# Sixteen-head attention: joined side products, and another division of the last pair's row sums

## The edit

- Queries: one product of 128 columns (two heads of 64) in place of two products whose weights hold each head twice. ScalarE then makes four copies of 64x256 instead of one of 128x512, VectorE two subtractions instead of one; "Q1" stands 2.2 tiles earlier in the plan.
- Row sums of pairs 0 to 6: two products with 64 columns of ones against 256 columns of totals, so that each sum stands on the 64 rows of its head; two reciprocals of 128x128; the accumulated result is multiplied by them ("AN") before one joined output product, which is added to x once. "N" stands 2.45 tiles later.
- The last pair keeps the old form of row sums, but GpSimd adds only chunks 0 to 2; VectorE adds the others and forms the total ("TS"). Its two heads are projected by products with 64 rows of weights each into ps_w and ps_m[1] ("TO"), before the reciprocals are waited for.
- The stage before copies out wqk and wvo once instead of twice, and wvo is no longer zeroed.

```diff
-            timed += [(window - 3, q1), (window - 2.9, dict(kind="Q1D", **f)), (base - LEAD - 0.1, dict(kind="MF", **f)), (base - LEAD + 0.2, q2)]
+            timed += [(window - 5.2, q1), (window - 5.1, dict(kind="Q1D", **f)), (base - LEAD - 0.1, dict(kind="MF", **f)), (base - LEAD + 0.2, q2)]
...
-            timed += [(base + KT - 0.35, dict(kind="A", **f)), (base + KT + 3.2, dict(kind="N", **f)), (base + KT + 11.2, dict(kind="O", **f))]
+            timed.append((base + KT - 0.35, dict(kind="A", **f)))
+            if s < G - 1:
+                timed += [(base + KT + 5.65, dict(kind="N", **f)), (base + KT + 6.65, dict(kind="N2", **f)),
+                          (base + KT + 6.66, dict(kind="AN", **f)), (base + KT + 11.2, dict(kind="O", **f))]
+            else:
+                timed += [(base + after, dict(kind="TS", step=i, **f)) for i, after in enumerate((6.7, 6.8, 10.6, 10.65, 10.7))]
+                timed += [(base + KT + 1, dict(kind="TN", **f)), (base + KT + 2, dict(kind="TO", **f))]
...
 TensorE
+                elif k == "TO":
+                    pe.wait_ge(mf, at(op, "mf"))
+                    pe.wait_ge(ac, op["s"] + 1)
+                    for j in range(HG):
+                        part = slice(DC * j, DC * j + DC)
+                        for q in range(QT):
+                            r = nc.tensor.matmul((ps_w, ps_m[1])[j][:, q * D:(q + 1) * D], acc[part, op["par"], q * P:(q + 1) * P], wvo[part, op["s"], :], start=True, stop=True)
+                    r.then_inc(mj, 1)
...
-                        for j in range(HG):
-                            r = nc.tensor.matmul(ps_w[:, j * S:(j + 1) * S], wqk[:, op["s"] * HG + j, :, :].rearrange("p k c -> p (k c)"),
-                                                 g.xnT[:, 0, :], start=True, stop=True)
+                        heads = wqk[:, op["s"] * HG:(op["s"] + 1) * HG, :].rearrange("p j c -> p (j c)")
+                        r = nc.tensor.matmul(ps_w[:, 0:S], heads, g.xnT[:, 0, :], start=True, stop=True)
...
+                        for j in range(HG):
+                            r = nc.tensor.matmul(ps_w[DC * j:DC * j + DC, 0:S], g.ones[:, 0:DC], total[:, op["par"], j * S:(j + 1) * S],
+                                                 start=True, stop=True)
+                    elif k == "O":
+                        pe.wait_ge(normed, op["s"] + 1)
                         for q in range(QT):
-                            for j in range(HG):
-                                c0 = j * S + q * P
-                                r = nc.tensor.matmul(ps_w[:, q * HG + j:q * HG + j + 1], total[:, op["par"], c0:c0 + P], g.ones[:, 0:1], start=True, stop=True)
-                    elif k == "O":
-
-                        pe.wait_ge(ac, op["s"] + 1)
-                        for q in range(QT):
-                            r = nc.tensor.matmul(ps_w[:, q * HG * D:(q + 1) * HG * D], acc[:, op["par"], q * P:(q + 1) * P],
-                                                 wvo[:, op["s"], :, :].rearrange("p j d -> p (j d)"), start=True, stop=True)
+                            r = nc.tensor.matmul(ps_w[:, q * D:(q + 1) * D], acc[:, op["par"], q * P:(q + 1) * P],
+                                                 wvo[:, op["s"], :], start=True, stop=True)
...
 ScalarE
-                    nc.scalar.activation(q_a[:, op["par4"], :], ps_w[:, 0:N], ACT.Copy).then_inc(qc, 1)
+                    for j, half in ((0, 0), (1, 1), (0, 1), (1, 0)):
+                        nc.scalar.activation(q_a[DC * half:DC * half + DC, op["par4"], j * S:(j + 1) * S],
+                                             ps_w[DC * j:DC * j + DC, 0:S], ACT.Copy).then_inc(qc, 1)
...
 VectorE
+                        nc.vector.tensor_tensor(q_b[0:DC, op["par4"], j * S:(j + 1) * S], ps_w[DC * j:DC * j + DC, 0:S],
+                                                q_a[DC * j:DC * j + DC, op["par4"], j * S:(j + 1) * S], ALU.subtract).then_inc(mf, 1)
...
-                    nc.vector.reciprocal(rec[:, op["par"], :, :].rearrange("p q j -> p (q j)"), ps_w[:, 0:QT * HG]).then_inc(mf, 1)
+                    nc.vector.reciprocal(rec[:, op["par"], 0:P], ps_w[:, 0:P]).then_inc(inverted, 1)
+                elif k == "N2":
+                    nc.vector.reciprocal(rec[:, op["par"], P:S], ps_w[:, P:S]).then_inc(mf, 1)
+                elif k == "AN":
+                    dve.wait_ge(inverted, op["s"] + 1)
+                    dve.wait_ge(mf, at(op, "mf"))
+                    dve.wait_ge(ac, op["s"] + 1)
+                    nc.vector.tensor_tensor(acc[:, op["par"], :], acc[:, op["par"], :], rec[:, op["par"], :], ALU.mult).then_inc(normed, 1)
...
+                    nc.vector.tensor_tensor(g.xb[:, 0, :], ps_w[:, 0:S], g.xb[:, 0, :], ALU.add).then_inc(mf, 1)
+                elif k == "TS":
...
+                        r = nc.vector.tensor_tensor(other, chunk(3), chunk(4), ALU.add)
...
+                        r = nc.vector.tensor_tensor(mine, mine, other, ALU.add)
...
+                        r = nc.vector.tensor_tensor(mine, mine, chunk(5), ALU.add)
...
+                        r = nc.vector.tensor_tensor(mine[0:LAST, 0:N], mine[0:LAST, 0:N], chunk(6)[0:LAST, 0:N], ALU.add)
+                    else:
+                        r = nc.vector.tensor_tensor(total[:, op["par"], :], mine[:, 0:N], mine[:, N:2 * N], ALU.add)
+                    r.then_inc(tail_sum, 1)
...
 GpSimd
-                if op["kind"] == "PV" and op["chunk"] > 0:
+                if op["kind"] == "PV" and 0 < op["chunk"] < (NCH if op["s"] < G - 1 else 3):
...
 the stage before, ScalarE
-                    r = nc.scalar.activation(g.wqk[:, k * 8:(k + 1) * 8, :, :],
-                                             ps_t[k][:, :].rearrange("p (h c) -> p h c", c=DC)[:, :, None, :].broadcast_to([P, 8, 2, DC]),
+                    r = nc.scalar.activation(g.wqk[:, k * 8:(k + 1) * 8, :], ps_t[k][:, :].rearrange("p (h c) -> p h c", c=DC),
                                              ACT.Copy, scale=next_scale)
...
-                    for j in range(2):
-                        part = slice(j * DC, (j + 1) * DC)
-                        r = nc.scalar.activation(g.wvo[part, 4 * k:4 * k + 4, j, :], ps_q[k][part, :].rearrange("p (s d) -> p s d", d=D), ACT.Copy)
+                    r = nc.scalar.activation(g.wvo[:, 4 * k:4 * k + 4, :], ps_q[k][:, :].rearrange("p (s d) -> p s d", d=D), ACT.Copy)
```

More of the change, by code:

```diff
@@ L828, in emit @@
                             nc.gpsimd.memset(q16[:, n, :, :], 0.0).then_inc(zeroed, 1)
-                        if first:
-                            nc.gpsimd.memset(g.wvo[:, :, :, :], 0.0)
                 elif k == "KD":
@@ L1187, in folded_attention @@
         sum_w, total = sb("sum_w", [P, 2, 2 * N]), sb("total", [P, 2, N])
-        acc, rec = sb("acc", [P, 2, S]), sb("rec", [P, 2, QT, HG])
+        acc, rec = sb("acc", [P, 2, S]), sb("rec", [P, 2, S])
         warm = sb("warm", [P, 1])
@@ L1195, in folded_attention @@
         mj, mf, qc = sem("side"), sem("side_free"), sem("q_cast")
-        ac, xs, sp_ = sem("acc_out"), sem("x_added"), sem("summed")
+        ac, sp_ = sem("acc_out"), sem("summed")
+        inverted, normed, tail_sum, tail_added = sem("inverted"), sem("normed"), sem("tail_sum"), sem("tail_added")
         LEAD = 4.5
@@ L1212, in folded_attention @@
                 timed += [(base + 2 * k - 2, dict(kind="S", chunk=k, queries=q2, **f)), (base + after[k], dict(kind="PV", chunk=k, **f))]
-            timed += [(base + KT - 0.35, dict(kind="A", **f)), (base + KT + 3.2, dict(kind="N", **f)), (base + KT + 11.2, dict(kind="O", **f))]
+            timed.append((base + KT - 0.35, dict(kind="A", **f)))
[5 more added lines that the diff above has]
+                timed += [(base + KT + 1, dict(kind="TN", **f)), (base + KT + 2, dict(kind="TO", **f))]
         timed += [(KT * (1 + s) + 1, dict(kind="H", part=s)) for s in range(4)]
         incs = {"H": {}, "S": dict(qk=1, ex=1), "PV": dict(pv=1), "M": dict(mm=1, mr=1), "MF": dict(nm=1),
-                "Q1": dict(mj=1, mf=1, qc=1), "Q1D": {}, "Q2": dict(mj=1, mf=1), "A": dict(ac=1),
-                "N": dict(mj=1, mf=1), "O": dict(mj=1, mf=1, xs=QT * HG)}
-        plan = Plan(timed, incs, dict(qk=0, ex=SB, pv=PB, mm=0, mr=MB, nm=0, mj=0, mf=1, qc=0, ac=0, xs=0))
+                "Q1": dict(mj=1, mf=HG, qc=2 * HG), "Q1D": {}, "Q2": dict(mj=1, mf=1), "A": dict(ac=1),
+                "N": dict(mj=1), "N2": dict(mf=1), "AN": {}, "O": dict(mj=1, mf=1),
+                "TS": {}, "TN": dict(mj=1), "TO": dict(mj=1)}
+        plan = Plan(timed, incs, dict(qk=0, ex=SB, pv=PB, mm=0, mr=MB, nm=0, mj=0, mf=1, qc=0, ac=0))
         sides = {(op["kind"], op["s"]): op for op in plan.steps if op["kind"] in ("N", "O")}
@@ L1286, in emit @@
                         keep_busy()
+                elif k == "TN":
+                    pe.wait_ge(tail_sum, 5)
+                    pe.wait_ge(mr, at(op, "mr"))
+                    for q in range(QT):
+                        for j in range(HG):
```

(55 more changed lines are left out.)

## What the kernel has to compute

```python
# second attention: 256 queries of width 128 per core, 1601 context rows of width 64, 16 heads of 64
qh = (q @ Wq).reshape(B, N, 16, 64).transpose(0, 2, 1, 3)
kh = (kv @ Wk).reshape(B, M, 16, 64).transpose(0, 2, 1, 3)
vh = (kv @ Wv).reshape(B, M, 16, 64).transpose(0, 2, 1, 3)
scores = jnp.einsum('bhnd,bhmd->bhnm', qh, kh) * scale
attn = jax.nn.softmax(scores, axis=-1)
out = jnp.einsum('bhnm,bhmd->bhnd', attn, vh)
return out.transpose(0, 2, 1, 3).reshape(B, N, 1024) @ Wo + bo
```

## Where the time went without the edit

| what | us |
|---|---|
| time, median of 3 runs (545.52 to 546.74) | 546.55 |
| the profiled execution's own time | 546.26 |
| its span on the slowest core (8 cores: 537.2 to 544.4) | 544.4 |
| TensorE busy over the span | 476.6 |
| VectorE / ScalarE / GpSimd busy | 327.9 / 308.6 / 312.9 |
| the attention's first query product starts | 154.87 |
| its last addition to x ends | 319.80 |
| a VectorE reciprocal of 128x16 in the stage before | 0.25 |

### Its profile

The page is one execution under the profiler, slowest core; times in us unless marked ns, Lnnn a source line. Parts: engine busy times, 40 slices in busy tenths (PEclk is TensorE's granted clock), DMA queues, the critical chain, the costliest instruction groups (busy, mean ns, idle before and its releaser), DMA issues. The chain is left out here.

```text
span 544.4 us, 10541 instructions; the slowest of 8 cores (537.2 to 544.4 us)
## 1 busy us (share of the span) xinstructions
PE 476.6 (88%) x4056; PEld 276.7 (51%) x4056; DVE 327.9 (60%) x732; ACT 308.6 (57%) x496; POOL 312.9 (57%) x241
## 2 busy tenths in 40 slices
PE   6799999868878999999999778895978999998585
PEld 4445555527323555555555467643644555555363
DVE  5588888149658465656562047244736888881563
ACT  5677898733513454535444415334657778997453
POOL 3899588317001887788778900040538997992034
PEclk8899999965569999999999959696979999999688
DMA  6200032050010000000000000001020001320000
GB/s 144 88 3 2 22 82 79 8 121 2 0 40 0 1 1 1 1 0 2 1 0 2 1 12 1 1 2 42 1 55 9 2 3 44 85 84 25 1 1 10
DMA packets 10108, 13.34 MB, mean 25 GB/s; under 512 B 3382, under 2 KB 5569, under 8 KB 9931
## 3 DMA queue, kind: packets, MB, share of 16 engines
q1 hardware_dynamic: 9899, 12.27, 8.7%
q10 hardware_dynamic: 160, 0.41, 0.3%
HBM read 12.54 MB, written 0.13 MB: 23 GB/s over the span
## 5 line engine op out<-in xcount | busy, mean ns | idle before, releaser
L748 DVE TENSOR_REDUCE a_mx<-a_ps_m 128x1 f32<-128x512 f32 x192 | 122.6, 685 | 29.1 <-PE a_ps_m L507 28.2
L635 ACT ACTIVATE a_prob<-a_ps_s 128x1024 f32<-128x1024 f32 (+1 forms) x112 | 105.2, 960 | 23.4 <-PE a_ps_s L464 19.6
L1403 DVE TENSOR_REDUCE a_mx<-a_ps_m 128x1 f32<-128x400 f32 (+1 forms) x128 | 68.9, 570 | 41.0 <-PE a_ps_m L1283 39.7
L1346 ACT ACTIVATE a_prob<-a_ps_s 128x1024 f32<-128x1024 f32 (+1 forms) x56 | 53.5, 962 | 52.2 <-PE a_ps_s L1260 52.0
L1453 POOL TENSOR_TENSOR a_sum_w<-a_sum_w,a_prob 128x1024 f32<-128x1024 f32 x32 | 75.2, 2351 | 8.7 <-ACT a_prob L1346 5.0
L507 PE MATMUL a_ps_m<-a_k,a_q 128*128 128x512 f16 (+1 forms) x256 | 70.7, 339 | 0.5 <-DVE a_mx L748 0.5
L464 PE MATMUL a_ps_s<-a_q,a_k 128*128 128x512 f16 (+1 forms) x208 | 63.2, 381 | 1.3 <-ACT a_q L667 0.7
L484 PE MATMUL a_ps_o<-a_prob,a_v 128*9 128x128 f32 (+1 forms) x1664 | 54.5, 273 | 0.0
L484 PEld LDWEIGHTS a_ps_o<-a_prob,a_v 128*9 128x9 f32 (+1 forms) x1664 | 40.7, 90 | 16.6 <-issue 16.2
L1272 PE MATMUL a_ps_o<-a_prob,ctx_v 128*64 128x256 f32 (+1 forms) x416 | 48.7, 383 | 0.0
L1449 POOL TENSOR_TENSOR a_sum_w<-a_prob 128x1024 f32<-128x1024 f32 x8 | 18.8, 2345 | 46.9 <-ACT a_prob L1346 46.9
(11 more groups left out here) (387 smaller groups left out, 851.4 us busy)
## 6 DMA issues: line engine op xcount, KB each, us to landing
a_raw_w<-in_f_wg SPq DMA_DIRECT2D x7, 256.0 KB, 4.6
a_raw_w<-in_f_wu SPq DMA_DIRECT2D x7, 256.0 KB, 3.1
a_raw_w<-in_f_wd SPq DMA_DIRECT2D x7, 256.0 KB, 3.0
weights<-in_f_we SPq DMA_DIRECT2D x1, 512.0 KB
weights<-in_a_wq SPq DMA_DIRECT2D x1, 512.0 KB, 5.7
weights<-in_a_wo SPq DMA_DIRECT2D x1, 512.0 KB, 7.6
weights<-in_f_w SPq DMA_DIRECT2D x2, 256.0 KB, 2.8
ctx_v<-in_ctxV SPq DMA_DIRECT2D x1, 416.0 KB, 5.5
```

The costliest lines, as they stand in the source:

```text
L635: nc.scalar.activation(prob[0:n, m % PB, 0:width], op["slot"][0:n, 0:width], ACT.Exp).then_inc(ex, 1)
L748: nc.vector.reduce_max(mx[:, op["par"], op["j"], op["piece"]:op["piece"] + 1], bank[:, 0:n], AX.X).then_inc(mr, 1)
L1346: nc.scalar.activation(prob[0:n, m % PB, 0:width], ps_s[m % SB][0:n, 0:width], ACT.Exp).then_inc(ex, 1)
L1403: nc.vector.reduce_max(mx[:, op["q"], op["j"], op["piece"]:op["piece"] + 1], ps_m[(op["count"]["mm"] - 1) % MB][:, 0:n], AX.X).then_inc(mr, 1)
```

## On the chip

Change in run time: +2.2%.

The changed kernel takes 558.24 us (median of 4 runs, 555.95 to 560.54) against 546.03 us before (4 runs): ratio 1.0223, 95% interval 1.0184 to 1.0262. It is slower by about 12 us, where 14 us less were forecast. A kernel's time in this document is the median of all its executions, some of which fall in a slower state (up to 590.65 us for the kernel before); ratios and their intervals are taken from the fast ones alone.

A forecast was written before the change was run, and what follows sets the result against it. The prediction took TensorE to bound the attention between first and last head pair. From 546.5 us it took 7.5 us net for the pairs (about 9.5 less 2 given back) and 6.5 for the tail: 532.5 us, range 528 to 539.

The forecast's parts named there:

- TensorE sets the pair's length: Folded attention, first to last head pair: TensorE is the bound, busy 17.17 us of one pair's 17.40 us.
- the query product: Each pair's queries on TensorE: one joined product in place of two saves about 0.43 us.
- The work saved on TensorE: Three side products shrink in each pair: together 1.35 us a pair, about 9.5 us over seven periods.
- the output product: Each pair's output product on TensorE: falls to four passes of 128 columns, saving 0.32 us.
- the row sums: Each pair's row sums on TensorE: four passes of 64 output rows, 0.46 us, which is 0.6 us less.
- part is given back: Seven periods of head pairs: VectorE's larger reciprocals and ScalarE's four query copies take 2 us off the saving.
- strongest way to a slower end: Head pairs: reciprocals and copies holding the shared bank stall TensorE over 3.5 us a pair, near 549 us; slower 0.03.
- The reciprocals: VectorE, each pair: two of 128x128 at an estimated 0.9 us each, between maxima that TensorE's next products wait for.
- The tail: After the last exponential: VectorE takes additions, projections run into two banks without waiting for the reciprocal; saves 6.5 us.

## Review

### Why the prediction was wrong

The forecast was 532.5 us, 14 us faster; the kernel became 12 us slower, 558.24 us. Point by point:

- That TensorE sets the pair's length was right for the kernel before, though the 17.40 us that the forecast took for a pair was a stretch inside one; a middle pair took 18.12 us, with 17.83 us of TensorE. With the new query form and the tail's part alone, everything else in its old form and place, a pair fell from 18.12 to 17.70 us, the 0.43 us of the query product that was left out.
- The work saved on TensorE was somewhat over-sized, 1.35 us a pair. From one group's start to the next instruction, the query product fell from 0.86 to 0.43 us, the output product from 0.86 to 0.44 us, and the row sums only from 0.81 to 0.58 us, where 0.6 us less were forecast: 1.08 us in all.
- **The step that failed is "part is given back": 2 us in seven pairs.** It priced VectorE's new reciprocals and counted ScalarE's four query copies without a price of their own, and it took no account of where in the pair VectorE meets them. Given back was the whole saving and 16 us more.
- **The main cause of the slower kernel is the new place of the query step.** It was moved 2.2 tiles ahead, away from the 3.67 us of probabilities times values, beside which TensorE needs no maximum. There VectorE, which works in order, waits 0.9 to 1.6 us for the copies and subtracts for 0.87 us, while TensorE, whose products for the maxima have two banks, stands still for 1.5 to 2.2 us; then its clock is often granted at half. Seven pairs took 137.8 us in place of 121.7, with a mean clock of 0.93 in place of 1.00. Moving nothing but the query product and its copies two tiles further ahead, so that VectorE finds them nearly ready, brought the kernel from 558.24 to 546.89 us and the clock back to 1.00. With old row sums, the new query form took 142.3 us for seven pairs at the new place (570.53 us) and 119.2 us at the old one (542.07 us). In that pair of runs the place of the row sums moved too, but in both their reciprocal is one of 0.18 us; and where VectorE waited the same 0.89 us for the copies in both, TensorE lost 1.47 us at the new place and nothing at the old one. The query step was not moved back alone, with everything else as in the change.
- The lost clock costs about as much as the stalls. The three pairs whose mean clock was 0.77, 0.92 and 0.85 lost 12.3 of the 16.1 us (19.27, 21.23 and 22.72 us in place of 14.71, 18.13 and 18.12); the four that kept the full clock lost 3.8 us together. In all seven TensorE waited 11.9 us for maxima in place of 1.0, and at 0.93 of the clock over 137.7 us some 9.6 us of full-clock time are missing (0.07 times 137.7, an upper estimate, since TensorE could not have used all of it). The Trainium skill, TensorE: Matmul & The Clock Gate, section What's actually happening, says that "the default state is throttled, and activity releases the throttle"; the trace agrees as far as it goes: the clock fell right after 2.19 us without a product, but other pairs with a stall of 1.9 us kept it.
- The forecast's strongest way to a slower end, given a chance of 0.03, was that the reciprocals and the copies that hold the shared bank stall TensorE, near 549 us. It had the copies right, but not how: TensorE waited for maxima, which VectorE took late, and not for the bank. The reciprocals were priced well (0.9 us estimated, 0.95 us measured) and were not the cause: the change put them beside the long products, just where the queries had been, and there no wait for them was seen. With the old row sums and their short reciprocal, but the query step at its new place, the kernel was slower, 570.53 us. Put back in the open, with the query step at its old place, the new reciprocals gave back about 2.0 us a middle pair, and in the last one they and the multiplication stopped TensorE for 1.75 us: the whole change with both jobs at their old places took 550.53 us, still more than the kernel before. Of the two long jobs that VectorE has in a pair, the change sheltered the reciprocals and put the query step outside.
- The tail was right: 6.5 us forecast, 7.0 us measured in the trace. In the kernel's time less arrives: with the tail's part alone it took 543.55 us, 2.8 us less. Behind the attention its slowest core took 228.6 us, with a mean clock of 0.76 in one 50 us stretch, and another core 224.0 us, with 0.86 there. The forecast took a gain on every core for a gain on the slowest one.
- So the sum is: pairs +16.1 us, start +0.7, tail -7.0, which makes +9.7 us in the attention; the rest of the 14.2 us between the two profiled spans is core 7's later stages, 230.2 us in place of 224.6, less 1.0 us won ahead of the attention. On core 4 of the same execution the later stages took 224.6 us. Windows of the changed kernel's later stages on core 7 and, below, on core 4:

```profile
330.00:400.00 70.00, 59.57 (x300) 39.48 (x299) 31.96 (x102) 27.14 (x62) 7.12 (x10) 0.67 0.04 11
```

```profile
330.00:400.00 70.00, 57.98 (x356) 41.36 (x356) 37.74 (x114) 30.90 (x74) 12.05 (x17) 0.82 0.04 11
```

Why the clock is granted so differently on two cores that run the same program stays open; no run here tells. Also open is why some stalls of 1.5 to 1.9 us cost the clock and others did not: in the changed kernel pair 1, with a stall of 1.92 us, had 0.92 of the clock on core 0 (20.55 us) and 1.00 on core 7 (18.94 us).

### What to carry to other kernels

In a pipeline with two banks between two engines, ask of each instruction that an in-order engine must wait for what the other engine does meanwhile: beside 3.67 us of independent products, 0.9 us of waiting and 0.9 us of work were free; a few products earlier, waits of 0.9 to 1.6 us cost 1.5 to 2.2 us and then, in some pairs, the clock. Work saved on the bounding engine (1.08 us a pair here) is worth less than one such stall, so price the place in the order before the operation. And a gain in one stage counts only as far as it reaches the slowest core.

### What the runs showed that was not expected

The multiplication of 128x256 by the reciprocals, both operands in SBUF, took 0.43 us at best and up to 2.26 us while GpSimd was adding. Timeline of the changed kernel, a long one with GpSimd's instructions around it, and below a short one:

```profile
217.93 7.35 POOL L1528 TENSOR_TENSOR a_sum_w<-a_sum_w,a_prob 128x1024 f32<-128x1024 f32 x3
223.31 2.26 DVE L1457 TENSOR_TENSOR a_acc<-a_acc,a_rec 128x256 f32<-128x256 f32 x1
```

```profile
281.26 7.57 POOL L1528 TENSOR_TENSOR a_sum_w<-a_sum_w,a_prob 128x1024 f32<-128x1024 f32 x3
286.19 0.43 DVE L1457 TENSOR_TENSOR a_acc<-a_acc,a_rec 128x256 f32<-128x256 f32 x1
```

The long one ends at 225.57 us, 0.29 us after GpSimd's group ends at 225.28 us: it looks like a wait for GpSimd's running addition and then the work. The short one falls, by an estimate from the group's length (281.26 plus two thirds of 7.57 us), just between GpSimd's second and third addition, and the three took 7.57 us in place of 7.35. The Trainium skill, GPSIMD Engine Reference, section 1. Specifications, gives the SBUF interfaces as shared with VectorE, with contention for instructions with two SBUF inputs; the trace agrees, with these times beside it. In the change it cost little, as it stood beside the long products.
